# Unequal chunks of 24 and 16 panels in the last two blocks of a two-pass product, with a normalization behind it

**Trace summary.** How to read it: one execution, slowest core, us unless ns; L and a number is a source line. 1 busy time by engine, 2 the same in 40 slices (tenths; PEclk the granted TensorE clock), 3 DMA queues, 4 the chain that set the end, 5 groups by cost and what they waited for, 6 DMA issues and landing times.

```text
span 394.1 us, 15178 instructions
## 1 busy us (share of the span) xinstructions
PE 380.8 (97%) x7046; PEld 253.9 (64%) x7046; DVE 270.0 (69%) x277; ACT 103.2 (26%) x255; POOL 86.6 (22%) x100
## 2 busy tenths in 40 slices
PE   8989999999999999999999999999999999999990
PEld 8868766656666666666666666666666666666770
DVE  5997634765629394765849394855749493999864
ACT  2122210401431350161026014301611350152232
POOL 2300030303079130304031330403041130302022
PEclk9999999999999999999999999999999999999997
DMA  7999999999994988989798988989798988300021
GB/s 233 331 362 367 386 386 385 386 386 387 384 384 153 333 280 271 326 288 331 245 342 275 311 272 288 325 274 320 265 325 276 345 268 286 106 3 3 3 68 67
DMA packets 61300, 108.63 MB, mean 276 GB/s; under 512 B 2219, under 2 KB 15148, under 8 KB 61238
## 3 DMA queue, kind: packets, MB, share of 16 engines
q1 hardware_dynamic: 60928, 107.52, 79.2%
q10 hardware_dynamic: 310, 0.15, 0.1%
HBM read 106.35 MB, written 1.31 MB: 273 GB/s over the span
## 4 chain that ended last, share of the span: by engine, by line
PE 81%; SPq 7%; DVE 5%; DMA 3%; ACT 1%; issue 1%; POOLq 0%; POOL 0%; DVEq 0%
PE psum L778 41%; PE psum L733 38%; SPq L317 6%; DMA ring<-in_adj_dram 3%; DVE ring L565 3%; PE psum L795 1%; DVE turned L565 1%; PE psum L803 1%; ACT y_rep L408 1%; SPq L287 1%; POOLq L55 0%; POOL x_all L374 0%; DVE x_all L638 0%; DVE turned L632 0%; DVE h_sums L673 0%
## 5 line engine op out<-in xcount | busy, mean ns | idle before, releaser
L565 DVE STREAM_TRANSPOSE turned<-ring 128x1280 f32<-128x1280 f32 x140 | 198.4, 1478 | 66.4 <-PE psum L778 65.9
L733 PE MATMUL psum<-ring,e_all 128*64 128x256 f32 (+2 forms) x1760 | 179.0, 361 | 0.7 <-DMA ring<-in_adj_dram 0.6
L778 PE MATMUL psum<-turned,y_rep 32*64 32x320 f32 x4480 | 159.1, 430 | 1.3 <-ACT y_rep L408 1.0
L733 PEld LDWEIGHTS psum<-ring,e_all 128*64 128x64 f32 x1760 | 118.9, 137 | 61.6 <-issue 11.4
L778 PEld LDWEIGHTS psum<-turned,y_rep 32*64 32x64 f32 x4480 | 98.7, 132 | 57.2 <-issue 8.8
L357 POOL TENSOR_TENSOR h_sums<-h_new,h_sums 128x320 f32<-128x320 f32 x72 | 60.4, 872 | 270.6 <-ACT h_new L421 270.6
L408 ACT COPY y_rep<-y_own 32x256 f32<-32x256 f32 (+2 forms) x152 | 59.4, 391 | 91.7 <-DVE y_own L575 89.9
L421 ACT COPY h_new<-psum 128x320 f32<-128x320 f32 x72 | 28.9, 428 | 156.4 <-PE psum L778 137.4
L575 DVE STREAM_TRANSPOSE y_own<-psum 128x256 f32<-128x256 f32 (+2 forms) x11 | 4.6, 418 | 42.5 <-PE psum L733 42.5
L565 DVE STREAM_TRANSPOSE ring<-ring 128x1280 f32<-128x1280 f32 x20 | 28.1, 1473 | 0.1
L778 PE MATMUL psum<-ring,y_rep 32*64 32x320 f32 x640 | 22.8, 430 | 0.1
(11 more groups left out here) (56 smaller groups left out, 78.5 us busy)
## 6 DMA issues: line engine op xcount, KB each, us to landing
ring<-in_adj_dram SPq DMA_DIRECT2D x90, 1024.0 KB, 6.5
ring<-in_adj_dram SPq DMA_DIRECT2D x10, 640.0 KB, 10.3
ring<-in_adj_dram SPq DMA_DIRECT2D x10, 384.0 KB, 7.2
x_all<-in_x_dram SPq DMA_DIRECT2D x5, 256.0 KB, 4.9
out_dram<-x_all SPq DMA_DIRECT2D x2, 384.0 KB, 2.5
out_dram<-x_all SPq DMA_DIRECT2D x2, 256.0 KB, 2.1
ring<-in_constants_dram ACTq DMA_DIRECT2D x1, 96.0 KB, 3.2
ring<-in_weights_dram ACTq DMA_DIRECT2D x1, 32.0 KB, 3.0
```

The source lines that it names most:

```text
L565: nc.vector.transpose(slot(n).rearrange("p (m t i) -> p t m i", i=Q, m=GA), of.rearrange("p t (m j) -> p t m j", j=Q)).then_inc(t_ready, 1)
L733: mm = pe.matmul(y_ps(b)[D * c:D * (c + 1), 0:cols], e_all[:, t * D:(t + 1) * D], panels(b)[:, t, cols * c:cols * (c + 1)], start=(t == 0) ...
L778: mm = pe.matmul(h_ps(b, chunk)[g][D * h:D * (h + 1), 0:PW], y_rep[b % 2][rows, m * D:(m + 1) * D], by_half[rows, i, h], start=(m == 0 and ...
```

**Timings so far.**

- median of three runs: 396.32 us (395.57 to 396.94)
- the profiled execution: 395.91 us
- its span: 394.1 us
- TensorE matmul busy: 380.8 us (97%)
- VectorE busy: 270.0 us (69%)
- ScalarE busy: 103.2 us (26%)
- GpSimd busy: 86.6 us (22%)

**Computes.**

```python
u = par_u[0] * par_u[1] * (diag_u[:, None] * ego_u @ W_u) + ego_u
i = par_i[0] * par_i[1] * (diag_i[:, None] * ego_i @ W_i) + ego_i
e = jnp.concatenate([u, i], axis=0)
h = adj @ (adj.T @ e)
mu = jnp.mean(h, axis=-1, keepdims=True)
var = jnp.var(h, axis=-1, keepdims=True)
out = (h - mu) * jax.lax.rsqrt(var + LN_EPS) * ln_gamma + ln_beta + res
...
x = _layernorm(x + out, axis=-1)
```

**Change tried.** The first chunk of each of the last two blocks has 24 panels and the second 16. A slot is then 1536 or 1024 columns wide instead of 1280, and three slots of 24 panels fit into `turned`. Slots that go into the ring get new places. In PREV's first chunk two of the loads of LAST's y are multiplied after four slots. The order of late slots changes (five of PREV's second chunk, LAST's first chunk, the other three), and the last y is turned after six late slots instead of eight. The normalization pieces become 12, 12, 8 and 8 panels; on VectorE the second first-chunk piece's sum of squares and the second inversions of both go behind the last additions, the addition of piece 0 goes to GpSimd, and the scaling of piece 3 is no longer shared.

```diff
-    PW = PA // 2 * Q
+    CUT = [PA] * (NB - 2) + [PA + SUP] * 2
+    PW = (PA + SUP) // 2 * Q
...
-    LATE = [(PREV, 8, 12), (LAST, 0, 8), (PREV, 12, 16), (LAST, 8, 16)]
-    NORM = [(0, 8), (8, 12), (20, 8), (28, 12)]
-    OWN = 8
+    LATE = [(PREV, 8, 13), (LAST, 0, 8), (PREV, 13, 16), (LAST, 8, 16)]
+    NORM = [(0, 12), (12, 12), (24, 8), (32, 8)]
...
+        def chunk_of(b, k):
+
+            return (0, CUT[b]) if k < SA[b] else (CUT[b], NT - CUT[b])
+
+        def slot(b, k):
+            size = GA * chunk_of(b, k)[1] * Q
+            if b < PREV:
+                at = number(b, k) % R * SLOT
+            elif b == PREV and k < 8:
+                at = k % 3 * size
+            elif b == PREV:
+
+                at = (k - 8 if k < 13 else k - 11) * size
+                return first_panels(PREV)[:, at:at + size]
+            elif k < 4:
+
+                at = 5 * GA * (NT - CUT[PREV]) * Q + k * size
+                return first_panels(PREV)[:, at:at + size]
+            elif k < 7:
+                at = (k - 4) * size
+            elif k == 7:
+                return first_panels(PREV)[:, 0:size]
+            else:
+                at = (k - 8) * size
+                return first_panels(LAST)[:, at:at + size]
+            return turned[:, at:at + size]
...
-            scale_z(0, 0)
-            scale_z(1, 0)
-            scale_z(2, 0)
-            scale_z(3, OWN)
+            add_c(0)
+            scale_z(0)
+            scale_z(1)
+            scale_z(2)
...
             square_z(0)
             square_z(1)
             root_z(0)
-            root_z(1)
             square_h(2)
             square_h(3)
             root_h(2)
+            root_z(1)
             root_h(3)
...
+                elif b == PREV:
+
+                    dve.wait_ge(t_used, n - 2)
                 elif n >= R:
                     dve.wait_ge(t_used, n - R + 1)
...
-            y_after[FREE + 8] = LAST
+            y_after[FREE + 6] = LAST
...
             invert(0)
             scale_g(0)
-            add_c(0)
             invert(1)
             scale_g(1)
             add_c(1)
             reduce_z(0)
-            invert_z(0)
-            reduce_z(1)
-            invert_z(1)
...
                 last.then_inc(h_last, 1)
 
+
+            reduce_z(1)
+            invert_z(0)
             invert(2)
             scale_g(2)
             add_c(2)
+            invert_z(1)
             invert(3)
...
-            for b in range(3, LAST):
+            for b in range(3, PREV):
                 product(b, 0, 8)
                 behind(b + 1, 5, 6, 7, 8, 9)
-                if b < PREV:
-                    product(b, 8, 16)
-                    behind(b + 2, 0, 1, 2, 3, 4)
-
-            product(PREV, 8, 12)
+                product(b, 8, 16)
+                behind(b + 2, 0, 1, 2, 3, 4)
+
+            product(PREV, 0, 4)
+            behind(LAST, 5, 6)
+            product(PREV, 4, 8)
+            behind(LAST, 7, 8, 9)
+
+            product(PREV, 8, 13)
             product(LAST, 0, 8)
-            product(PREV, 12, 16)
-            product(LAST, 8, 10)
+            product(PREV, 13, 16)
+            product(LAST, 8, 11)
             turn_h(0)
             sum_squares(0)
-            product(LAST, 10, 11)
             turn_h(1)
             sum_squares(1)
             product(LAST, 11, 16)
```

More of the change, by code:

```diff
@@ L63, in gnn_layer @@
         turned = sb("turned", [P, R * SLOT])
-        h_sums = sb("h_sums", [P, 2 * 4 * PW])
+        h_sums = sb("h_sums", [P, NT // 2 * P])
         h_new = [sb(f"h_new{i}", [P, PW]) for i in range(2)]
@@ L229, in number, with first_panels @@
                 n += k1 - k0
[L231 to L241, removed]
+        def chunk_of(b, k):
[20 more added lines that the diff above has]
+            return turned[:, at:at + size]
+        def first_panels(b):
+            return ring[:, HALF[b] * NT * W:(HALF[b] * NT + CUT[b]) * W]
         def y_of(b, c, dh):
@@ L250, in y_to, with sums_of @@
             return by_part[Q * g:Q * (g + 1), c, dh]
-        def sums_of(chunk, g):
-            return h_sums[:, 4 * PW * chunk:4 * PW * (chunk + 1)].rearrange("p (t g i) -> p g t i", g=4, i=Q)[:, g]
+        def sums_of(b, chunk, g):
+            t, n = chunk_of(b, chunk * SA[b])
+            return h_sums[:, t // 2 * P:(t + n) // 2 * P].rearrange("p (t g i) -> p g t i", g=4, i=Q)[:, g]
         def moved(b, chunk):
@@ L260, in sums_in, with sums_new @@
         def sums_in(b, chunk, g):
-            return h_ps(b, chunk)[g][:, 0:PW].rearrange("p (t i) -> p t i", i=Q)
+            return h_ps(b, chunk)[g][:, 0:chunk_of(b, chunk * SA[b])[1] // 2 * Q].rearrange("p (t i) -> p t i", i=Q)
+        def sums_new(b, chunk, n):
+            return h_new[n % 2][:, 0:chunk_of(b, chunk * SA[b])[1] // 2 * Q].rearrange("p (t i) -> p t i", i=Q)
         def x_batch(k):
@@ L320, in _ @@
             for k in range(4):
-                sp.wait_ge(out_ready[k], 2 if k == 3 else 1)
+                sp.wait_ge(out_ready[k], 1)
                 s, n = NORM[k][0] // SUP, NORM[k][1] // SUP
@@ L353, in add_sums @@
                     if b >= 2:
-                        pool.wait_ge(h_added, moved(b - 1, chunk) + g + 1)
-                    to = sums_of(chunk, g)
-                    nc.gpsimd.tensor_tensor(to, h_new[n % 2][:, :].rearrange("p (t i) -> p t i", i=Q), to,
+                        pool.wait_ge(h_added, moved(PREV, 0) if b == PREV else moved(b - 1, chunk) + g + 1)
+                    to = sums_of(b, chunk, g)
+                    nc.gpsimd.tensor_tensor(to, sums_new(b, chunk, n), to,
                                             ALU.add).then_inc(h_added, 1)
@@ L368, in _, with add_c, scale_z @@
                     center_c(b - 4)
-            def scale_z(k, t0):
-                pool.wait_ge(rstd2_ready[k], 1)
-                z = by_panel(rows_of(x_all, k))[:, t0:]
-                nc.gpsimd.tensor_tensor(z, z, on_rows(panels_of(rstd2, k)[:, t0:]), ALU.mult).then_inc(out_ready[k], 1)
-            scale_z(0, 0)
-            scale_z(1, 0)
-            scale_z(2, 0)
-            scale_z(3, OWN)
+            def add_c(k):
+                pool.wait_ge(gz_ready[k], 1)
+                pool.wait_ge(c_ready, NBATCH)
+                nc.gpsimd.tensor_tensor(rows_of(x_all, k), rows_of(gz_all, k), rows_of(x_all, k), ALU.add).then_inc(z_ready[k], 1)
+            def scale_z(k):
+                pool.wait_ge(rstd2_ready[k], 1)
+                z = by_panel(rows_of(x_all, k))
+                nc.gpsimd.tensor_tensor(z, z, on_rows(panels_of(rstd2, k)), ALU.mult).then_inc(out_ready[k], 1)
+            add_c(0)
+            scale_z(0)
+            scale_z(1)
+            scale_z(2)
         @block.scalar
@@ L414, in move_sums @@
                     if b == 0:
-                        nc.scalar.copy(sums_of(chunk, g), sums_in(b, chunk, g)).then_inc(h_out, 1)
+                        nc.scalar.copy(sums_of(b, chunk, g), sums_in(b, chunk, g)).then_inc(h_out, 1)
                     else:
@@ L420, in move_sums @@
                             act.wait_ge(h_added, n - 1)
-                        nc.scalar.copy(h_new[n % 2][:, :].rearrange("p (t i) -> p t i", i=Q), sums_in(b, chunk, g)).then_inc(h_moved, 1)
+                        nc.scalar.copy(sums_new(b, chunk, n), sums_in(b, chunk, g)).then_inc(h_moved, 1)
             copy_y(0)
@@ L441, in square_h @@
                 if k == 0:
-                    act.wait_ge(t_used, FREE + 16)
+                    act.wait_ge(t_used, FREE + 12)
                 if k == 0:
@@ L547, in turn @@
                 n = number(b, k)
-                chunk, at = k // SA[b], GA * Q * (k % SA[b])
+                at = GA * Q * (k % SA[b])
+                t, panels_n = chunk_of(b, k)
                 if at == 0:
-                    for s in range(NS // 2 * chunk, NS // 2 * (chunk + 1)):
+                    for s in range(t // SUP, (t + panels_n) // SUP):
                         landed(dve, b, s)
[L552 to L557, removed]
+                if b == LAST and k >= 8:
+                    dve.wait_ge(t_ready, FREE + 13)
+                elif b == PREV and k >= 13:
+                    dve.wait_ge(t_used, FREE + k - 10)
+                elif b == LAST and k == 7:
+                    dve.wait_ge(t_used, FREE + 2)
+                elif b == LAST and k >= 4:
                     dve.wait_ge(t_used, FREE)
@@ L561, in turn @@
                     dve.wait_ge(t_ready, FREE)
+                elif b == PREV:
+                    dve.wait_ge(t_used, n - 2)
                 elif n >= R:
                     dve.wait_ge(t_used, n - R + 1)
-                of = panels(b)[:, PA * chunk:PA * (chunk + 1), at:at + GA * Q]
-                nc.vector.transpose(slot(n).rearrange("p (m t i) -> p t m i", i=Q, m=GA),
+                of = panels(b)[:, t:t + panels_n, at:at + GA * Q]
+                nc.vector.transpose(slot(b, k).rearrange("p (m t i) -> p t m i", i=Q, m=GA),
```

(17 more changed lines are left out.)

**Forecast.** TensorE was taken to set the pace up to the last product, followed by a tail of engines waiting for each other. Tail -1.95, first chunk's normalization +1.0, wait for y -0.3: -1.25 us, so 395.0 us, range 394.1 to 396.7.

**Effect.** Run time stayed within half a per cent, down by 0.34%.

Nineteen runs of each kernel gave a median of 395.10 us after the change (393.62 to 397.41) against 396.31 before (395.57 to 402.64). The ratio is 0.9966, with a 95% interval of 0.9952 to 0.9980: the kernel is faster by 0.34%, some 1.2 to 1.35 us. The profiled execution took 395.10 us with a span of 393.3.

The account below looks back on a forecast made before the run.

Parts of the forecast that it names:

- TensorE sets the pace up to the last product, and its time goes by columns: Last two blocks' products: TensorE idles only briefly, products keep their columns; the last five slots go from 5.64 to about 4.5 us.
- The rival: Products with 256 columns: matmuls stay at 35.2 ns, 512 lose 7 ns each, 3.6 us, giving 398.6 us; chance of slower 0.10.
- Three buffers do not starve TensorE: First chunk: two loads put into its middle are 3.5 us of other work, keeping VectorE ahead by 1 us or more.
- 0.3 us of the wait for y go: Before LAST's products: y is turned once complete and five small slots cover half its copy, taking 0.3 off the 0.67 us wait.
- The first chunk's four more panels cost 1.0 us on TensorE: Normalization ahead of the last product: at 0.13 us a panel, about 0.5 for each of two passes, +1.0 us.
- The sum for the stage, +0.7: Up to the last product: +1.0 us for the first chunk's normalization and -0.3 for the wait for y.
- The tail gets 1.95 us shorter: After the last product: the second chunk's part shrinks from 12 panels to 8, less 0.15 for work pushed back; -1.95 us.
- The 0.90 us on TensorE: Tail, second chunk's normalization: TensorE's work gets shorter by 0.45 + 0.45 us.
- the 0.27 in scaling: Tail, second chunk's scaling with 8 panels instead of 12: 0.96 to 0.69 us, 0.27 less.
- The 0.27 in the addition: Tail, second chunk's addition with 8 panels instead of 12: 0.96 to 0.69 us, 0.27 less.
- the 0.63 of the sum: Tail savings: about 0.2 us in the sum of squares and 0.43 in the last scaling (1.12 to 0.69).
- The work put behind the last sums costs 0.15 us: Tail: the work pushed behind the last sums fills VectorE's waits and costs 0.15 us.

**Why the prediction was right, and where it was not.**

The main cause: the second chunk of the last two blocks has 16 panels instead of 20, so less of the normalization follows the last product: its last piece has 8 panels instead of 12. The tail shrank from 15.16 to 12.91 us. The first chunk's larger share lies ahead of the last product and lengthened that stage by less, 49.07 to 49.76 us. With only the order changed and the chunks left at 20 and 20 panels, the tail stayed at 15.17 us and the first stage got 0.37 us shorter (ratio 0.9986). The whole change measured 0.9966, 395.10 us, where 395.0 was forecast. Two smaller moves of the change were in no run by themselves: the addition of piece 0 by GpSimd, and the last scaling by VectorE alone. The second belongs to the smaller piece: its 8 panels are as many as VectorE had as its share of the 12 before.

Milestones in us after the end of the last product, from the timelines (the last row is the tail). In the fourth column the changed kernel has the first chunk's inversions and second sum of squares put back ahead of the last sums; in the fifth it holds GpSimd's scaling of piece 1 until VectorE's last addition is done:

| | before | order only | after | first chunk's work back ahead | scaling held |
|---|---|---|---|---|---|
| TensorE's last sum of squares ends | 5.74 | 5.74 | 4.84 | 7.13 | 4.84 |
| last addition of the residual ends | 8.29 | 8.29 | 7.28 | 9.11 | 6.83 |
| last scaling ends | 12.21 | 12.21 | 10.29 | 12.13 | 9.92 |
| span ends | 15.16 | 15.17 | 12.91 | 14.78 | 12.93 |

Point by point:

- *TensorE sets the pace up to the last product, and its time goes by columns.* Right. Five slots with 256 columns took 4.57 us, with 320 they took 5.64 (28.6 and 35.2 ns a matmul). The rival, that matmuls of 256 columns get no shorter and cost 3.6 us, did not occur. The Trainium skill, "TensorE: Matmul & The Clock Gate", section "Wait — 56ns, not 53.3ns?", states a floor of about 25 ns from one matmul's start to the next, however few columns they have. The 28.6 ns measured here lie above it and do not test it.
- *Three buffers do not starve TensorE.* Right for PREV's first chunk: it does not wait within it. The prediction had VectorE 1 us or more ahead; in LAST's second chunk it was not. The weight loads waited 0.31 us for a transpose, which the sum did not have. It cost the matmuls 0.11 us: the same seven slots took 6.79 us with this wait and 6.68 in the kernel with the last y turned behind eight slots, where it is absent. VectorE's transposes end 4 us later on the clock of the span (374.89 against 371.02 us), 1.4 us after the first piece's root was there. What VectorE has to do for the first chunk ahead of the last sums still ended 0.6 us before the last product did (379.76 against 380.39 us).
- *0.3 us of the wait for y go.* It was 0.37, by the run with only the order changed. With the large slots and y behind eight slots, TensorE waits 2.78 us and the kernel takes 398.48 us.
- *The first chunk's four more panels cost 1.0 us on TensorE.* Too high by itself: its four passes took 5.45 us (370.37 to 375.82) against 4.65 (1.88 and 2.77 in two parts) before, +0.80. The 0.13 us a panel came from the length of one pass, 1.58 us for 12 panels. But the passes overlap at their ends: counted from start to start, four more panels in two kinds of pass cost 0.80 us, 0.10 a panel and pass. Two costs were missing from the sum: the 0.11 us for the transpose, and 0.16 for the five loads of LAST's y, which took 3.61 and 5.33 us from start to start in two parts and 8.78 in one. Together it is 1.07; the stage is 1.06 us longer than with the order alone. The sum for the stage, +0.7, met the measured +0.69 because a term too large stood for two that were missing. That is luck, not an exact forecast.
- *The tail gets 1.95 us shorter.* The mechanism was right, the terms were not all; it was 2.25. The 0.90 us on TensorE and the 0.27 in scaling came as forecast. The 0.27 in the addition did not: it took 1.14 us where 0.69 was forecast, since GpSimd was scaling piece 1 at the same time. With that scaling held back it took 0.69, but the kernel was not measurably faster (394.94 us): the store of piece 1 then went out later, beside the last two, and the end came 3.01 us after the last scaling instead of 2.62. Two terms gave more than forecast. From the addition's end to the last scaling's end it took 3.01 us instead of 3.92, 0.91 less against the 0.63 of the sum. And the last store of 256 KB instead of 384 left 2.62 us to the end instead of 2.95; the sum had no term for it. In the profile the whole change is worth 1.56 us, by the medians 1.21, and the forecast was 1.25: that the total came out to 0.1 us is in part chance.
- *The work put behind the last sums costs 0.15 us.* With the order alone it cost 0.01 us in the tail, as VectorE waits there for ScalarE and TensorE anyway. Put back ahead of the last sums in the changed kernel, it delayed them by 1.19 us in the trace and brought TensorE to its lower clock; the median rose by only 0.55 us, not clear of noise. The mean granted clock was lower (0.985 to 0.987, against 0.991 or more) in only three of its ten executions, the three slowest. The order has a price of its own in the changed kernel: it moves GpSimd's scaling of piece 1 onto VectorE's last addition, the 0.45 us above. With the work put back the addition took 0.69 us.

**What to carry to other kernels.**

Where dependent work on a piece follows the last product, make the last piece smaller, and count what moves ahead of it at the rate of the engine that sets the pace: here four panels cost 0.8 us there (1.06 with a wait and with the loads cut in two), and the tail got 2.25 us shorter. Larger pieces elsewhere change how long every step between two events takes, so what was placed by counting steps (y behind eight slots) must be placed again. A step put into another engine's waits is free only while it really is waiting, and a gain of 0.4 us just ahead of the stores can vanish in them if an earlier store is late.

**What the runs showed of the hardware that was not expected.**

VectorE's addition with both inputs in SBUF took 0.69 us for 512 columns, and 1.14 us when GpSimd had begun its own addition or multiplication in SBUF before it; it ended 0.55 us after GpSimd's. For 768 columns it was 0.96 and 1.22 us, and the end came 0.81 us after GpSimd's. In both cases VectorE ends some 0.15 us less than its own undisturbed time after GpSimd, as if it had stood still until GpSimd was done. VectorE's product of PSUM with SBUF, 0.69 us, ran beside the same work of GpSimd at no loss (385.81 us). The order counts: in the kernel before, GpSimd began 0.05 us after VectorE's last scaling and took 1.12 us for 256 columns, against 1.04 for 512 alone. The Trainium skill, "SBUF — State Buffer", section "Who interferes with whom", states that a VectorE instruction with two SBUF inputs contends with a GpSimd instruction that reads SBUF, and that the order of issue decides which of the two is blocked. The trace agrees, in both directions.

TensorE's granted clock is 1.00, which is the 2.4 GHz level, through the last products and the tail's first matmuls. In the run with the first chunk's work put back, TensorE idled for 1.62 us up to 381.79; the clock was 1.00 until 383.50 and had fallen to 0.50, the 1.2 GHz level, by 384.90. Eight matmuls that take 0.95 us took 1.71. Over the whole execution the mean granted clock was 0.985 to 0.987 in three of this kernel's ten executions, this one among them, and 0.991 to 0.994 in the others. In the run with y behind eight slots, after an idle time of 2.78 us, it was 0.73 in the next 1.2 us and then 0.50, and 128 matmuls took 7.11 instead of 5.42 us, until it rose again near 361 us. In the changed kernel TensorE idles only 0.49 us there and the fall comes behind its last matmul. A wait of TensorE can so cost more than its own length, though the mean clocks say that not every execution pays it.
